# Cross attentions with the mask inside the contraction of the score products, and experts' weights copied by GpSimd

### Which function is being tuned?

```python
# cross attention, twice per sequence, against 77 context rows
s = einsum("hqd,hkd->hqk", q, k) * 8 ** -0.5        # 16 heads, 512 x 77
s = where(mask, -BIG, s)                            # mask: 512 x 77, all heads alike
p = softmax(s, -1)
y = (p @ v) @ Wo                                    # residual and layer norm follow
# layer 0 mixture: top 2 of 8 experts per token
vals, idx = top_k(h @ gate_w + gate_b, 2)
out = sum_e(gelu(h @ w1[e] + b1[e]) @ w2[e] * cw[e])  # 128 -> 512 -> 128
```

### Which lines change?

The query buffer of the cross attentions moves into the arena and holds one head per slot: 77 rows with the transposed mask (copied to every head by one DMA), 48 rows of products and three of the maximum. The keys' buffer has an identity in the 77 rows and ones in the last three. The products with the mask go away, and a bank of maxima is made of four products of one head. The layer-0 experts' weights lie in SBUF in one buffer, and GpSimd copies a run-time expert out of it, where a DMA from DRAM brought it. The clearing of the keys' arena before S0 comes after the last key product. The ORDER table is made anew (not shown).

```diff
         self.ks = low.bitcast(BF16).rearrange("p (h n) -> p h n", h=H)
+        self.cqs32 = low
+        self.cqs = self.ks
         self.spare = low
...
-        self.cbias_flat = sb(f"cbias{u}", [128, T * K2], BF16)
-        self.cbias = self.cbias_flat[:].rearrange("p (t n) -> p t n", t=T)
+        small = sb(f"small{u}", [128, 192], BF16)
...
-        w1 = sb("w1", [128, E, DFF])
-        b1 = sb("b1", [128, E, NB])
-        w2 = sb("w2", [128, E, NB, 128])
+        spread = sb("spread", [128, E, CHOSEN])
+        w1 = spread[:, :, 0:DFF]
+        w2 = spread[:, :, DFF:2 * DFF].rearrange("p e (c n) -> p e c n", c=NB)
+        b1 = spread[:, :, 2 * DFF:CHOSEN]
...
-        def stack(sp, L, p, name, scratch, dst, slots, done):
+        def stack(sp, L, p, name, scratch, dst, slots, done, crossed=False):
 
             sp.wait_ge(*p.at(f"{name}_parked", PARKED))
             for hf in range(2):
                 heads = slice(hf * (H // 2) + slots.start, hf * (H // 2) + slots.stop)
-                own = dst[PRODUCT_ROWS[hf]:PRODUCT_ROWS[hf] + SROW, heads if dst.shape[1] == H else slots]
+                if crossed:
+                    own = dst[CROSS_ROWS:CROSS_ROWS + SROW, heads]
+                else:
+                    own = dst[PRODUCT_ROWS[hf]:PRODUCT_ROWS[hf] + SROW, heads if dst.shape[1] == H else slots]
                 sp.dma_start(own.rearrange("p h n -> p (h n)"), scratch[:, :, heads].rearrange("c d h n -> (c d) (h n)"))\
                     .then_inc(L.sem(f"{name}_{done}"), 16)
...
+        def stack_cross_max(sp, L, p, g):
+            sp.wait_ge(*p.at("mrows", g + 1))
+            if g:
+                sp.wait_ge(*p.at("mstacked", 32 * g))
+            n = GROUP // 2
+            for hf in range(2):
+                at = hf * (H // 2) + g * n
+                sp.dma_start(L.cqs[CROSS_MAX:128, at:at + n, :], L.mrows[hf * 6:(hf + 1) * 6, g % 2, :])\
+                    .then_inc(L.sem("mstacked"), 16)
 
...
-            clear_edges(sp, L)
+            if j == 0:
+                sp.wait_ge(sem("w_done"), 1)
+                for lane in lanes:
+                    sp.wait_ge(lane.sem("ln"), 2 * T)
+            sp.dma_start(L.cqs32[CROSS_MAX:128, :], A["noedges"].rearrange("(c r) n -> c (r n)", c=3))\
+                .then_inc(L.sem("cleared"), 16)
+            yield
+            sp.wait_ge(*p.at("masks", 1))
+            sp.dma_start(L.cqs[0:K2], (L.shutt if j else L.cbiast).unsqueeze(1).to_broadcast([K2, H, S]))\
+                .then_inc(L.sem("covered"), 16)
             yield
             yield from park(sp, L, p, "k", L.ckd, L.ckpart)
             yield
             yield from park(sp, L, p, "q", L.qd, L.qpart)
             yield
-            stack(sp, L, p, "k", L.ckd, L.cks, slice(0, H // 2), "first")
-            yield
-            stack(sp, L, p, "q", L.qd, L.qs, slice(0, FIRST), "first")
-            stack(sp, L, p, "q", L.qd, L.qs, slice(FIRST, H // 2), "rest")
+            stack(sp, L, p, "k", L.ckd, L.cks, slice(0, H // 2), "first", True)
+            yield
+            stack(sp, L, p, "q", L.qd, L.cqs, slice(0, FIRST), "first", True)
+            stack(sp, L, p, "q", L.qd, L.cqs, slice(FIRST, H // 2), "rest", True)
             for step in range(CROSS_STEPS):
                 g = cross_turn(step - 1)
                 if g is not None:
                     yield
-                    stack_max(sp, L, p, g)
+                    stack_cross_max(sp, L, p, g)
...
             def max_bank(n):
                 g, t = n // T, n % T
                 o = take_bank(pe, p, order, ring, ("max", n))
-                nc.tensor.matmul(o[:, 0:GROUP * K2].rearrange("p (h k) -> p h k", k=K2), identb[:],
-                                 L.cbias[:, t, :].unsqueeze(1).to_broadcast([128, GROUP, K2]), start=True, stop=False)
-                for i in range(GROUP // 2):
-                    s = g * GROUP // 2 + i
-                    last = nc.tensor.matmul(o[:, 2 * i * K2:2 * (i + 1) * K2].rearrange("p (h k) -> p h k", k=K2),
-                                            L.qs[:, s, t * 128:(t + 1) * 128], L.cks[:, s::H // 2, :],
-                                            start=False, stop=(i == GROUP // 2 - 1))
+                for i in range(GROUP):
+                    n = key_of(g * GROUP + i)
+                    last = nc.tensor.matmul(o[:, i * K2:(i + 1) * K2], L.cqs[:, n, t * 128:(t + 1) * 128], L.cks[:, n, :],
+                                            start=True, stop=True)
                 last.then_inc(L.sem("tok"), 1)
 
             def key_scores(h):
                 o = take_bank(pe, p, order, ring, ("key", h))
                 if h % GROUP == 0:
-                    pe.wait_ge(*p.at("mstacked", 16 * (h // GROUP + 1)))
-                nc.tensor.matmul(o, identb[0:K2, :], L.shutt if j else L.cbiast, start=True, stop=False)
-                nc.tensor.matmul(o, keys_of(L, h), L.qs[:, h // 2, :], start=False, stop=True)\
+                    pe.wait_ge(*p.at("mstacked", 32 * (h // GROUP + 1)))
+                nc.tensor.matmul(o, keys_of(L, h), L.cqs[:, key_of(h), :], start=True, stop=True)\
                     .then_inc(L.sem("key"), 1)
 
...
-            pe.wait_ge(*p.at("masks", 1))
+            pe.wait_ge(*p.last("covered"))
...
             if j:
+                nc.gpsimd.tensor_scalar(L.shutt, L.maskt[:], -BIG, None, ALU.mult).then_inc(L.sem("masks"), 1)
+                yield
                 pool.wait_ge(*p.at("k32", 1))
                 yield from split_pool(pool, L, p, "k", L.ckpart, L.ckres, L.ck32)
                 yield
             else:
                 pool.wait_ge(*p.at("mask_loaded", 32))
             if j == 0:
-                nc.gpsimd.tensor_scalar(L.cbias[:], L.mask0, -BIG, None, ALU.mult)
                 nc.gpsimd.tensor_scalar(L.cbiast, L.mask0t, -BIG, None, ALU.mult).then_inc(L.sem("masks"), 1)
             else:
-                nc.gpsimd.tensor_scalar(L.shutt, L.maskt[:], -BIG, None, ALU.mult).then_inc(L.sem("masks"), 1)
                 nc.gpsimd.tensor_tensor(L.nrm[:], xall[:, p.b], over_tiles(rows[:, R["x1_o"], :]), ALU.add)\
                     .then_inc(L.sem("xb"), 1)
...
-                nc.gpsimd.memset(L.ks32, 0.0).then_inc(L.sem("filled"), 1)
                 yield
                 pool.wait_ge(*p.at("shut_exp", 1))
                 pool.wait_ge(*p.at("values", 2))
                 shut = L.shut.rearrange("p t (h c) -> p t h c", c=OW)
                 nc.gpsimd.tensor_tensor(shut, shut, L.rmax[:].unsqueeze(3).to_broadcast([128, T, H, OW]), ALU.mult)\
                     .then_inc(L.sem("shut_sums"), 1)
+                yield
+                pool.wait_ge(*p.last("key"))
+                nc.gpsimd.memset(L.ks32, 0.0).then_inc(L.sem("filled"), 1)
...
-            nc.gpsimd.tensor_scalar(L.cbias[:], L.mask1, 0.0, -BIG, ALU.is_equal, ALU.mult)
...
-            def fetch(j):
-                if j >= FETCHED:
-                    sp.wait_ge(*p.at("down", TURNS.index((1, j - FETCHED)) + 1))
-                e = sp.value_load(L.over[0:1, j:j + 1], min_val=0, max_val=E - 1)
-                sp.dma_start(L.fetched[j % FETCHED], A["spread"][:, bass.ds(e, 1), :].rearrange("p a n -> p (a n)"))\
-                    .then_inc(L.sem(f"fetched{j % FETCHED}"), 16)
...
-                    pe.wait_ge(*p.at(f"fetched{e % FETCHED}", 16 * (e // FETCHED + 1)))
+                    pe.wait_ge(*p.at("fetched", e + 1))
...
+            def fetch(j):
+                if j == 0:
+                    pool.wait_ge(*p.at("over", 1))
+                elif j == 2:
+                    pool.wait_ge(*p.at("tturned", 3))
+                elif j >= FETCHED:
+                    pool.wait_ge(*p.at("down", TURNS.index((1, j - FETCHED)) + 1))
+                e = pool.value_load(L.over[0:1, j:j + 1], min_val=0, max_val=E - 1)
+                nc.gpsimd.tensor_copy(L.fetched[j % FETCHED], spread[:, bass.ds(e, 1), :].rearrange("p a n -> p (a n)"))\
+                    .then_inc(L.sem("fetched"), 1)
+
             for t in range(T):
                 yield
                 if t == 0:
@@ -1815,6 +1834,9 @@
                 for k in range(2):
                     nc.gpsimd.indirect_dma_start(L.td, bass.IndirectOffsetOnAxis(ap=L.slots[:, k, t:t + 1], axis=0),
                                                  L.nrm[:, t, :], None).then_inc(L.sem("moved"), 16)
+            for j in range(OVER):
+                yield
+                fetch(j)
...
-        experts = [(b2[:], A["b2"]), (b1[:], A["b1"]), (w1[:], A["w1"]), (w2[:], A["w2"])]
+        experts = [(b2[:], A["b2"]), (spread[:], A["spread"])]
...
-                    sp.dma_start(edge_rows(lane.cks32[:, 0:H * K2 // 2]), A["cedges"]).then_inc(sem("edges"), 16)
+                    sp.dma_start(lane.cks32[CROSS_MAX:128, 0:H * K2 // 2], A["cedges"]).then_inc(sem("edges"), 16)
+                    sp.dma_start(lane.cks32[0:K2, 0:H * K2 // 2], A["cident"]).then_inc(sem("edges"), 16)
```

More of the change, by code:

```diff
@@ L44 @@
 MAX_ROWS = 61
+CROSS_ROWS = K2
+CROSS_MAX = K2 + SROW
```

(67 more changed lines are left out.)

### What does the profiler show before the change?

The page is one execution under the profiler, slowest core; times in us unless marked ns, Lnnn a source line. Parts: engine busy times, 40 slices in busy tenths (PEclk is TensorE's granted clock), DMA queues, the critical chain, the costliest instruction groups (busy, mean ns, idle before and its releaser), DMA issues.

```text
span 1249.4 us, 19931 instructions
## 1 busy us (share of the span) xinstructions
PE 1020.6 (82%) x7052; PEld 599.4 (48%) x7128; DVE 757.8 (61%) x1964; ACT 608.5 (49%) x1196; POOL 440.1 (35%) x828
## 2 busy tenths in 40 slices
PE   6967757887879798879798877788879898968996
PEld 4964322334335387634365431234434467924464
DVE  4564589876567531467536579995587712368443
ACT  2023438653346475346442536854526474624751
POOL 3041133224343626263313331125434435354421
PEclk9587969889889898989889977998989898979998
DMA  8113000012421245622112200012142136613011
GB/s 285 54 33 90 22 0 1 20 43 70 107 74 36 65 124 159 188 67 53 36 34 79 72 11 1 1 44 79 52 119 46 42 87 191 188 45 103 2 35 51
DMA packets 71562, 87.79 MB, mean 70 GB/s; under 512 B 18822, under 2 KB 59894, under 8 KB 70903
## 3 DMA queue, kind: packets, MB, share of 16 engines
q1 hardware_dynamic: 68550, 81.83, 23.1%
q0 software_dynamic: 2048, 4.20, 1.0%
q10 hardware_dynamic: 864, 0.48, 0.1%
HBM read 58.80 MB, written 28.86 MB: 70 GB/s over the span
## 4 chain that ended last, share of the span: by engine, by line
PE 52%; DVE 23%; issue 7%; POOL 6%; ACT 5%; DMA 5%; SPq 1%; another core or an unknown queue 0%; ACTq 0%; POOLq 0%; DVEq 0%
PE banks L1507 5%; PE banks L1744 5%; PE banks L1758 4%; DVE sb_rmax L1636 4%; PE banks L1495 4%; DVE sb_arena L1427 3%; PE banks L1482 3%; PE banks L1960 2%; DVE sb_arena L1422 2%; PE banks L516 2%; PE banks L992 2%; PE banks L652 2%; PE banks L723 2%; PE banks L982 2%; PE banks L1950 2%
## 5 line engine op out<-in xcount | busy, mean ns | idle before, releaser
L1636 DVE TENSOR_REDUCE sb_rmax<-banks 128x1 f32<-128x384 f32 (+3 forms) x352 | 208.3, 636 | 113.0 <-PE banks L1484 111.2
L1565 ACT ACTIVATE sb_arena<-banks 128x512 f32<-128x512 f32 x320 | 179.3, 596 | 146.4 <-PE banks L1495 139.1
L1594 POOL TENSOR_SCALAR_AFFINE_SELECT sb_arena<-sb_arena 128x256 f32<-128x256 f32 x256 | 99.8, 409 | 154.2 <-ACT sb_arena L1565 154.1
L1358 ACT ACTIVATE sb_arena<-banks,sb_negmax 128x512 f32<-128x512 f32 x192 | 115.6, 698 | 46.3 <-PE banks L1303 37.0
L1482 PE MATMUL banks<-sb_arena,sb_qs 128*128 128x384 bf16 (+3 forms) x488 | 122.2, 315 | 14.4 <-DVE sb_rmax L1636 4.8
L1495 PE MATMUL banks<-sb_qs,sb_arena 128*128 128x384 bf16 (+3 forms) x492 | 112.5, 312 | 26.1 <-DVE sb_rmax L1636 11.9
L506 POOL TENSOR_SCALAR sb_var<-sb_mv 128x4 f32<-128x4 f32 x40 | 13.3, 333 | 264.0 <-DVE sb_mv L491 263.9
L1071 ACT ACTIVATE sb_arena<-banks 77x512 f32<-77x512 f32 x128 | 71.7, 587 | 52.9 <-PE banks L983 41.2
L1507 PE MATMUL banks<-sb_arena,sb_values 128*9 128x256 f32 (+7 forms) x1024 | 95.0, 468 | 1.3 <-POOL sb_arena L1594 0.7
L1484 PE MATMUL banks<-sb_trib,sb_identb 128*128 128x128 bf16 (+2 forms) x352 | 89.9, 255 | 4.3 <-issue 1.4
L1427 DVE TENSOR_SCALAR sb_arena<-sb_arena,sb_bw 128x2048 f32<-128x2048 f32 x64 | 87.2, 1373 | 2.1 <-ACT sb_arena L1358 0.4
(11 more groups left out here) (338 smaller groups left out, 2199.3 us busy)
## 6 DMA issues: line engine op xcount, KB each, us to landing
sb_arena<-in_spread SPq DMA_DIRECT2D x28, 514.0 KB, 4.0
sb_qs<-q_scratch SPq DMA_DIRECT2D x32, 288.0 KB, 4.6
q_scratch<-sb_region SPq DMA_DIRECT2D x16, 384.0 KB, 2.6
sb_arena<-k_scratch SPq DMA_DIRECT2D x16, 288.0 KB, 6.6
sb_arena<-in_chosen SPq DMA_DIRECT2D x8, 514.0 KB, 3.6
sb_w<-in_w SPq DMA_DIRECT2D x2, 2048.0 KB
q_scratch<-sb_region SPq DMA_DIRECT2D x16, 256.0 KB, 2.2
y_scratch<-sb_region SPq DMA_DIRECT2D x28, 128.0 KB, 3.9
```

Source lines behind the costliest of these rows:

```text
L1358: i = nc.scalar.activation(L.dist[h % 3][:, kb, :], (b2_, b3)[h % 2], ACT.Abs, bias=L.zk[:, kb, h:h + 1])
L1565: nc.scalar.activation(L.probs[:, u % SLOTS, :], bank_of(SELF_ORDER, ring, ("key", u)), ACT.Exp)\
L1594: i = nc.gpsimd.affine_select(out=o, in_=o, pattern=[[0, 2], [1, 128]], compare_op=ALU.is_ge, fill=0.0, base=0, channel_multiplier=-1)
L1636: nc.vector.tensor_reduce(L.rmax[:, t, g * GROUP + h0:g * GROUP + h0 + nh], bank_of(SELF_ORDER, ring, ("max", step))[:, 0:nh * kl] .rearra ...
```

### What were the times without the change?

| | before |
|---|---|
| time, median of 3 | 1251.19 us (1246.61 to 1256.47) |
| the profiled execution: its own time | 1251.1 us |
| its span | 1249.4 us |
| mean granted clock of TensorE | 0.896 |
| busy: VectorE, ScalarE, GpSimd | 757.8, 608.5, 440.1 us |
| moved by DMA | 87.79 MB, mean 70 GB/s |
| highest slices after the first (of 40, 31 us each) | 188 and 191 GB/s |
| chain of waits: TensorE, VectorE | 52%, 23% |

### What happened to the run time?

The kernel now needs 2.8% more time.

The changed kernel takes 1283.22 us (median of 4 runs, 1281.22 to 1293.05), the kernel before 1249.8 us on the same chip: a ratio of 1.0276, 95% interval 1.0208 to 1.0344. The change makes the kernel 33.4 us slower. The profiled execution has a span of 1279.5 us at a mean granted clock of 0.866, where before it was 0.896.

What follows compares the result with a forecast made beforehand. The prediction took TensorE to bound the kernel where the change acts, busy 82% of the span. Its terms, -23 us for products, +8 for mask transfers and -3 for the new order, gave -18 us, 1233 us, range 1210 to 1256.

Steps and rivals of the forecast that it cites:

- a saving of TensorE's time: Cross attentions: 28 to 46 us of TensorE's products go; counted at 60%, some 23 us.
- the new order: Whole kernel: the remade order of work was guessed to gain 3 us.
- The price of the mask's transfer: Start of cross stages: spreading 1.26 MB takes 6.7 us; charged 6 us at the first, 2 us for later ones.
- The mask products of the keys: Cross attentions: each of 128 key products loses a mask product of 0.22 us at full clock, 28 us.
- the 60%: Cross attentions: share counted of 28 to 46 us of TensorE, as VectorE and ScalarE take over part of the chain.
- The banks of maxima: Cross attentions: 128 banks lose a mask product, but two products become four of one head; saves 0 to 18 us.
- GpSimd's copies of the experts: Expert fetches: GpSimd copies replace 28 fetches, about 1.5 us each, 41 us in all; charged nothing.
- The way to a slower kernel: All eight cross stages: mask transfers hold up parking, GpSimd's copies delay the other lane; 1262 us; slower by over 1%: 0.16.

### Why was the prediction wrong?

The prediction was 1233 us, 18 us faster than before; the kernel came out at 1283.22 us, 33.4 us slower. The main cause of the loss is the transfer that copies the mask into 77 rows of 16 heads, 1.26 MB at each of the eight cross stages, ahead of the transfers of keys and queries. Added alone to the kernel before, it costs 24.7 us of the 33.4 (17 to 32 by the interval). Copied twice in the changed kernel, it costs another 60.9 us. Taken away, with VectorE copying in its place (21.8 us of busy time), it gives 14.1 us back.

The transfer is not the whole of the miss. The prediction was a saving of TensorE's time, 23 us, plus 3 us for the new order, less 8 us for the transfers. The transfer took 17 us more than charged. The other 34 to 35 us are on the side of the saving: beside the 24.7 us the change lost 8.7 us, where it should have won 26, and only a part of that has a measured cause.

- **The price of the mask's transfer.** This is the step that failed with a measured cause. The prediction charged 6 us at the first cross attention and 2 us for all the later ones, "which the other lane mostly hides". With the transfer alone added, the first cross attention ended 9.7 us later, and the later stretches with a cross attention grew by 6.3, 7.2 and 1.9 us (178.3 against 172.0, 63.4 against 56.2, 183.0 against 181.1). The other lane does not hide it. A cross stage starts with a chain of transfers, parks and then stacks, and 1.26 MB in front of them are 7.7 us by the issue that is held behind such copies. TensorE's wait for the queries rose from 16.3 to 36.9 us with the transfer alone, and to 41.1 us in the changed kernel.
- **The mask products of the keys, 28 us by 128 times 0.22.** They are gone, but were not worth that. Put back into the changed kernel, they cost 13.8 us by the medians and 10 us by the ratios, with an uncertainty of some 10 us. The prediction counted 60% of each product's time, 17 us, which is near; the 60% was a guess.
- **The banks of maxima, 0 to 18 us.** At full clock four products of one head take 0.26 us, and the mask product with two products of two heads took 0.28. The prediction allowed 0.14 us if the columns set the pace and 0.28 us if each product took what one took before; the second is nearly the measured one. Half the columns did not make a product half as long. That saves 128 times 0.02, under 3 us, where the middle of the prediction's span, 9 us, went into the sum at 60%.
- **The clock, which the prediction left out.** This is the second step that failed: the sum took every removed product at its price at full clock. In the four stretches of the trace around the cross attentions the granted clock was 0.86, 0.93, 0.97 and 0.89, and became 0.74, 0.81, 0.76 and 0.70. So TensorE's work there fell by about a fifth at full clock (195 to 152 us, a rough estimate from busy time and clock), and its busy time by 11.6 us only, or 17 us against the run with the transfer alone. With the transfer alone added to the kernel before, the clock there was 0.81, 0.84, 0.89 and 0.87; with the transfer gone from the changed kernel it was 0.76, 0.81, 0.73 and 0.75. So the longer waits alone do not explain the fall, and with the transfer gone most of it stays. What it costs in all is not shown; one stage gives a measure. The X1 of the second pair of sequences took 65.7 us before (clock 0.89), 68.2 us with the transfer alone (0.87) and 72.7 us in the changed kernel (0.70). With the mask's products put back there it took 69.4 us (0.88), 3.3 us less with more work.
- **GpSimd's copies of the experts, charged nothing.** Right: a copy takes 1.04 us, less than the 1.5 us estimated, and the two stretches with the experts went from 228.7 and 217.9 us to 230.2 and 215.4 us, against 230.1 and 216.4 us with the transfer alone. The copies were not tested by themselves, and the order changed with them.
- **The new order, 3 us of gain.** A guess; nothing measured it by itself.
- **The way to a slower kernel.** The prediction named one, mask transfers that hold up the parking at all eight stages, and gave it 1262 us. The place was right. The time was 21 us too low, and the part laid on GpSimd does not show in the times of its stretches.

What stays open: the changed kernel is 7.8 us slower than the kernel before with the transfer alone, though the key products alone should have won 10 to 14 us on it. So some 20 us have no measured cause. The two kernels end every stretch up to the second BU within 2 us of each other, so the saving is missing from the start; the second X1 and S0 add the rest (191.1 us against 183.0). The lower clock, the later clearing of the keys' buffer (GpSimd's 3.51 us, which at 294.69 us, in the first X1, stand ahead of the other lane's split of keys in the chain of waits), two transfers of maxima for one, and the new order can each have a part in it, and no run took them apart.

### What carries over to other kernels?

Removing products by putting a term into the contraction moves it from TensorE to whoever fills the rows. Price that filling where it stands, at the start of a stage whose chain is already made of transfers, and by its full duration there; here the second lane did not hide it. Moving the transfer to another issuing engine and some microseconds later did not take it out of the way, it cost 21 us more. And before counting saved TensorE time, read the granted clock of the stage: the same products at half clock, or a shorter moving side, may return little of it.

### What did the runs show of the hardware?

TensorE's clock fell behind a wait and stayed low through full work. Windows of 4 us in the X0 of the second pair of sequences, before and after (length, TensorE's busy time, granted clock, DMA share, GB/s):

```profile
702.00:706.00 4.00, 3.65 (x35) 1.00 0.31 79
706.00:710.00 4.00, 4.00 (x37) 1.00 0.01 4
```

```profile
712.00:716.00 4.00, 0.59 (x9) 0.95 0.54 160
716.00:720.00 4.00, 3.46 (x12) 0.50 0.43 122
720.00:724.00 4.00, 3.93 (x17) 0.50 0.96 186
724.00:728.00 4.00, 4.00 (x28) 0.50 0.31 79
728.00:732.00 4.00, 4.00 (x34) 0.50 0.01 4
732.00:736.00 4.00, 4.00 (x30) 0.50 0.01 3
736.00:740.00 4.00, 2.35 (x26) 0.99 0.02 5
```

After a stretch in which it was busy 0.59 of 4 us, TensorE ran at 1.2 GHz for 20 us, though it was nearly always busy; before, the same stage ran at 2.4 GHz throughout (1.00 in every window from 690 to 734 us). With the contraction cut to 64 rows the clock of the windows around three of the four cross attentions was 0.53 to 0.55, with TensorE busy for 63.5 of 87, 65.2 of 74 and 69.7 of 80 us; around the fourth it was 0.72, with 60.9 of 74 us. With the same small transfer and all 128 rows it was 0.77 to 0.81.

While GpSimd cleared rows with a memset of 3.5 us, VectorE's first cast of the queries took 2.16 to 4.89 us at five of the eight cross stages, instead of 0.46, and in the run in which VectorE copied the mask, its copy took 5.62 us instead of 2.3 during another memset of 3.51 us. The Trainium skill, "SBUF — State Buffer", Who interferes with whom, says that these two engines share one pair of SBUF ports and that one of them can block the other for a whole instruction; on that, the trace agrees, as the longest cast, begun at 298.0 us while GpSimd was adding, ended at 302.9 us, and the memset behind that addition at 302.6 us.
